# An eight-core transformer kernel: TensorE products that nothing reads, added to its normalisation, retention and output stages

### What does this kernel compute?

```python
def _layernorm(x, axis=-1, eps=1e-05):
    m = jnp.mean(x, axis=axis, keepdims=True)
    v = jnp.var(x, axis=axis, keepdims=True)
    return (x - m) / jnp.sqrt(v + eps)
...
    x = x + _L0_attn_ref(_layernorm(x, axis=-1), ...)   # selective scan
    x = x + _L0_ffn_ref(_layernorm(x, axis=-1), ...)    # experts above a threshold
    x = x + _L1_attn_ref(_layernorm(x, axis=-1), ...)   # two blocks of retention and feed-forward
    x = x + _L1_ffn_ref(_layernorm(x, axis=-1), ...)    # two experts of eight
    x = x + _L2_attn_ref(_layernorm(x, axis=-1), ...)   # attention with a mask by pages
    x = x + _L2_ffn_ref(_layernorm(x, axis=-1), ...)    # experts on a twice-normalised x
    x = x + _L3_attn_ref(_layernorm(x, axis=-1), ...)   # causal attention
    x = x + _L3_ffn_ref(_layernorm(x, axis=-1), ...)    # gated attention and experts
```

### What was edited?

Products of the identity with itself, 128 x 128 by 128 x 512 in bf16, are put into TensorE's program. Nothing reads their result. In a normalisation (all but the first one) there are 6 at its start, 4 after the variances are ready, 2 after the shifts are ready (4 after the second variances in a twice-normed stage), and 4 (6) behind the transposes where no router follows. A retention gets 12 behind its last matmul, an output stage 3. They write to PSUM banks 6 or 0, which the stage does not use for anything else at that time. The waits that go with them are on semaphores that the stage had already.

```diff
--- before.py
+++ after.py
@@ -77,6 +77,13 @@
             eng.sem_clear(s)
 
 
+def unread_products(c, bank, count):
+
+    wide = c.ident_bf.unsqueeze(1).to_broadcast([P, GRP // P, P])
+    for _ in range(count):
+        c.nc.tensor.matmul(c.bank(bank), c.ident_bf, wide, start=True, stop=True)
+
+
 def norm_stage(c, name, src, dst, dst_t, rms=False, eps=LN_EPS, gain=None, bias=None, load=None, NT=NT, router=None, residual=None, unread=0):
 
 
@@ -153,8 +160,15 @@
                 return
             for _ in range(unread):
                 nc.tensor.matmul(c.bank(7), c.ident_bf, c.own_mask_bf, start=True, stop=True)
+            if not unread:
+                unread_products(c, UNREAD_BANK, 6)
             if router is not None:
                 router[1](pe)
+            if not unread:
+                pe.wait_ge(s_var, 1)
+                unread_products(c, UNREAD_BANK, 4)
+                pe.wait_ge(s_sh, 1)
+                unread_products(c, UNREAD_BANK, 2)
 
             def logits(g):
                 pe.wait_ge(s_cp, g + 1)
@@ -174,6 +188,8 @@
                     logits(g - 1)
             if router is not None:
                 logits(NG - 1)
+            elif not unread:
+                unread_products(c, UNREAD_BANK, 4)
 
 
 def twice_normed_stage(c, name, src, once, twice, twice_t, eps_again, gain=None, bias=None, load=None, arrived=None):
@@ -242,6 +258,11 @@
 
         @block.tensor
         def _(pe):
+            unread_products(c, UNREAD_BANK, 6)
+            pe.wait_ge(s_var, 1)
+            unread_products(c, UNREAD_BANK, 4)
+            pe.wait_ge(s_var2, 1)
+            unread_products(c, UNREAD_BANK, 4)
             for g in range(NG):
                 for t in range(TG * g, TG * g + TG):
                     if t in by_act:
@@ -250,9 +271,10 @@
                         pe.wait_ge(s_tile, t + 1 - len([x for x in by_act if x < t]))
                     ins = nc.tensor.transpose(c.bank(g)[:, (t % TG) * P:(t % TG + 1) * P], twice[:, t, :], c.ident[:])
                 ins.then_inc(s_tr, 1)
-
-
-LOGIT_BANK = 7
+            unread_products(c, UNREAD_BANK, 6)
+
+
+LOGIT_BANK, UNREAD_BANK = 7, 6
 
 
 def flat(t):
@@ -868,6 +890,7 @@
                     ins = nc.tensor.matmul(bank(g)[:, t * P:(t + 1) * P], src_t[:, (TG * g + t) * P:(TG * g + t + 1) * P], w,
                                            start=bias is None, stop=True, skip_group_check=bias is not None)
                 ins.then_inc(s_pe, 1)
+            unread_products(c, 6, 3)
 
         @block.scalar
         def _(act):
@@ -1064,13 +1087,6 @@
             store_half(sp, dram, kind, part, half, grp(parts[part][:, o, :], half)).then_inc(c.half_stored[half], 16)
 
 
-def unread_products(c, bank, count):
-
-    wide = c.ident_bf.unsqueeze(1).to_broadcast([P, GRP // P, P])
-    for _ in range(count):
-        c.nc.tensor.matmul(c.bank(bank), c.ident_bf, wide, start=True, stop=True)
-
-
 def inputs_stage(c, name, w, src, latent, q_t, k_t, v, parts, rest, v_buf, ops):
 
 
@@ -2018,6 +2034,7 @@
                 values(i)
                 if i + 2 < NTB:
                     scores(i + 2)
+            unread_products(c, 0, 12)
 
         @block.vector
         def _(dve):
```

### Where does the old version spend its time?

The page is one execution under the profiler, slowest core; times in us unless marked ns, Lnnn a source line. Parts: engine busy times, 40 slices in busy tenths (PEclk is TensorE's granted clock), DMA queues, the critical chain, the costliest instruction groups (busy, mean ns, idle before and its releaser), DMA issues. The chain is left out here.

```text
span 1341.3 us, 15340 instructions; the slowest of 8 cores (1303.7 to 1341.3 us)
## 1 busy us (share of the span) xinstructions
PE 1059.4 (79%) x5023; PEld 544.6 (41%) x5025; DVE 826.9 (62%) x2035; ACT 496.6 (37%) x718; POOL 332.1 (25%) x231
## 2 busy tenths in 40 slices
PE   5756477776844978978977899789988899957988
PEld 2212123223632653654542233357663334332337
DVE  4799898996686633641567888242226789356514
ACT  3735132332421133113322366643332366722343
POOL 0258597983034611530030000000001000020000
PEclk9778799998786868666779799979999799988657
DMA  2445366672200000001016330000003332005000
GB/s 77 114 145 164 103 196 195 207 197 113 79 1 34 1 0 1 1 0 44 1 30 143 96 80 24 9 1 1 0 1 102 89 95 64 2 3 119 2 1 5
DMA packets 28989, 85.10 MB, mean 63 GB/s; under 512 B 6126, under 2 KB 12142, under 8 KB 28110
## 3 DMA queue, kind: packets, MB, share of 16 engines
q1 hardware_dynamic: 28094, 82.74, 21.6%
q10 hardware_dynamic: 816, 1.38, 0.4%
HBM read 77.54 MB, written 4.52 MB: 61 GB/s over the span
## 5 line engine op out<-in xcount | busy, mean ns | idle before, releaser
L675 DVE TENSOR_TENSOR_SCAN scratch<-psum,scratch 128x1024 f32<-128x1024 f32 x64 | 144.9, 2279 | 4.2 <-ACT psum L530 2.3
L530 ACT ACTIVATE psum<-weights,small 128x1024 f32<-128x1024 f32 x64 | 71.5, 1118 | 160.4 <-DVE scratch L675 160.1
L1450 ACT ACTIVATE scratch<-psum 128x1024 f32<-128x1024 f32 (+1 forms) x96 | 88.5, 953 | 103.2 <-PE psum L1401 69.6
L407 PE MATMUL psum<-products,constants 128*128 128x512 f32 x176 | 95.8, 677 | 20.8 <-DVE products L683 20.8
L2391 DVE SCALAR_TENSOR_TENSOR x_stream<-psum,expert_weights,x_stream 128x128 f32<-128x128 f32 x128 | 36.0, 344 | 99.4 <-PE psum L2310 89.4
L2310 PEld LDWEIGHTS psum<-weights,scratch 128*128 128x128 f32 x704 | 88.3, 200 | 17.9 <-issue 16.7
L1476 DVE TENSOR_REDUCE small<-psum 128x1 f32<-128x512 f32 x128 | 84.7, 685 | 13.7 <-PE psum L1380 12.7
L2348 ACT ACTIVATE scratch<-psum,weights 128x512 f32<-128x512 f32 x80 | 55.0, 687 | 93.5 <-PE psum L2295 93.5
L2310 PE MATMUL psum<-weights,scratch 128*128 128x128 f32 x704 | 89.4, 284 | 0.0
L2295 PE MATMUL psum<-scratch,weights 128*128 128x512 f32 (+1 forms) x192 | 78.9, 561 | 3.9 <-ACTq L2335 2.2
L393 PE MATMUL psum<-scratch,part_rows_bf 96*128 96x512 bf16 x88 | 28.7, 409 | 56.8 <-DVE products L683 56.8
(11 more groups left out here) (408 smaller groups left out, 2066.0 us busy)
## 6 DMA issues: line engine op xcount, KB each, us to landing
normed<-bc_rows SPq DMA_DIRECT2D x43, 512.0 KB, 4.8
normed_again<-bc_rows SPq DMA_DIRECT2D x31, 512.0 KB, 5.0
normed_t<-bc_rows SPq DMA_DIRECT2D x10, 512.0 KB, 5.5
weights<-in_retention SPq DMA_DIRECT2D x1, 5068.5 KB, 16.7
weights<-in_gated_layer SPq DMA_DIRECT2D x5, 839.5 KB, 6.5
weights<-in_wide_experts SPq DMA_DIRECT2D x4, 699.0 KB, 4.9
k_parts<-scratch SPq DMA_DIRECT2D x18, 128.0 KB, 2.5
scratch<-q_parts SPq DMA_DIRECT2D x8, 288.0 KB
```

Of the source, the lines that this page charges most:

```text
L407: ins = nc.tensor.matmul(c.bank(SUM_BANK + g), c.ident, read[:, dve_before(m) % 2, g * GRP:(g + 1) * GRP], start=False, stop=m % NSTATE == ...
L530: nc.scalar.activation(decay[m % 2], delta[b][:, k, :], ACT.Exp, scale=neg_a[:, k, n:n + 1]).then_inc(s_dec, 1)
L675: nc.vector.tensor_tensor_scan(state[:, m % DEPTH, :], decay[m % 2], inp[:, m % DEPTH, :], 0.0, ALU.mult, ALU.add).then_inc(s_st, 1)
L1450: nc.scalar.activation(room_of(n, t)[:, 2 * pair:2 * pair + 2, 0:w], c.psum[:, first:first + 2, 0:w], ACT.Exp, scale=SCORE_SCALE).then_inc ...
```

### What were the times without the change?

| | us |
|---|---|
| median of 3 executions | 1332.69 |
| lowest and highest | 1332.25 and 1337.34 |
| the profiled execution's own time | 1343.04 |
| its span (slowest core, core 6) | 1341.3 |
| TensorE busy (PE) | 1059.4 (79%) |
| VectorE busy (DVE) | 826.9 (62%) |
| ScalarE busy (ACT) | 496.6 (37%) |
| GpSimd busy (POOL) | 332.1 (25%) |

### What was predicted before the run?

Where the change acts, each stage was taken as a serial chain, with TensorE waiting for statistics, then everything for TensorE at half clock. Gains of 34 us less 12 of costs gave 22 us faster: 1311 us, range 1288 to 1329.

### What happened to the run time?

Faster: a run takes 1.2% less time than it did.

The changed kernel takes 1317.64 us (median of 4, 1314.67 to 1319.70); the kernel before takes 1335.01 us beside it. The ratio is 0.9875, with a 95% interval of 0.9838 to 0.9912, so the change saves 1.25% or about 17 us. 1311 us was forecast, with a range of 1288 to 1329. In 13 later executions, beside the first four experiments, the kernel before took 1328.82 us (1324.14 to 1335.70), so 17 us is rather at the upper end. Executions in which the cores of one die ran at a lower clock and took over 1% longer count in the medians, but not in the ratios.

The account below looks back on a forecast made before the run.

Parts of the forecast that it names:

- The prediction's first step: In the normalisations, unread products hold TensorE's clock, or bring it back some microseconds sooner.
- halving the half-clock time behind eleven normalisations gives about 30 us, 5 of them behind the one over 16 tiles: Behind normalisations, half-clock busy time of 4 to 8 us each, 12 behind the 16-tile one, halves: about 30 us gained.
- the 2 to 3 of the prediction: Gain in us behind each touched normalisation, apart from the large one, from halving its half-clock busy time.
- the 5 us: Gain behind the normalisation over 16 tiles, from halving 12 us of busy time at half clock.
- output stages give perhaps 4 more: In output stages, transposes and products also run slowly; perhaps 4 us gained there.
- 8 us of delays: In normalisations, behind retentions and in outputs, products may delay later work, about 1 us per normalisation at half clock; 8 us together.
- 4 us for longer stretches at 0.81: In steady work, more activity may lengthen stretches at clock 0.81 instead of 1.00; 4 us taken off.
- 34 us of gain: About 30 us behind the eleven normalisations plus perhaps 4 in the output stages.
- 12 us of costs: 8 us for delays by the products plus 4 us for longer stretches at clock 0.81.
- The strongest rival: Clock stays at half through these stages; products delay normalisations, retentions and outputs about 1 us each: 1348 us; slower: chance 0.06.

Follow-up runs that it names:

- the first four experiments: The changed kernel with 8-column products, 1.0012; without retention and output products, 0.9887; without retention products alone, 0.9893; with normalisation products unpaced at the start, 0.9894.

### Why was the prediction right, and which of its terms were off?

The main cause, shown: the wide products keep TensorE's clock at 1.00 through the normalisations over 8 tiles, where it used to fall to 0.50 while TensorE stood idle, and the stages behind then do not have to run their first microseconds at half speed. With the products cut to 8 columns each, in the same places and with the same waits, the kernel took 1331.53 us and 1.0012 (0.9977 to 1.0046) of the time before; with the wide ones it took 0.9875 (0.9838 to 0.9912). The Trainium skill, page "TensorE: Matmul & The Clock Gate", section "Part 1: The HAM clock gate", puts it as "the default state is throttled, and activity releases the throttle"; by that rule the traces agree, with a feed-forward stage whose 16 first matmuls take 9.90 us with the narrow products and 7.11 with the wide ones.

The prediction's first step was that the products hold the clock or bring it back sooner. Right: it shows 1.00 on every core in the normalisations over 8 tiles ahead of feed-forward and second projection, where the mean was 0.59 to 0.65. The first normalisation over 8 tiles, a twice-normed one, stood at 0.50 on every core before and is at 0.71 to 0.85 after.

The stage lengths below are averages over the cores of one traced execution. Before the change they are those of cores 0 to 5, since cores 6 and 7 ran a part of that execution at a clock of 0.81.

The step "halving the half-clock time behind eleven normalisations gives about 30 us, 5 of them behind the one over 16 tiles" had the right mechanism and too large a size. The stages behind the normalisations gained 17 us: feed-forward 5.3 in two stages, projections 4.5, attention inputs 4.3, the normalisation and the experts behind it in the two-of-eight part 1.2, the two other expert stages 1.7 and 0.8; the inputs of the last attention took 0.9 longer, within their scatter from core to core. The feed-forward stages, the projections and the two attention inputs gained 1.7 to 2.7 us each, near the 2 to 3 of the prediction; the expert stages and the inputs of the last attention did not. The 16-tile normalisation gained 0.1 us instead of 5, and the experts behind it nothing. Its six products ended 3.29 us before the variances were ready, and on three cores the clock fell in the gap, on four later in the stage. With 18 products there the stage fell from 16.21 to 13.54 us on average, so the 5 us were mis-sized by a gap that could be read ahead: the statistics of 16 tiles take 3.2 us and the aggregation 1.2 before the variances.

The step "output stages give perhaps 4 more" measured 4.0: 3.3 behind the two retentions, 0.7 behind the first attention. The last output stage, at half clock already, is 0.8 us longer, since its three products take 1.49 us and end it.

The step "8 us of delays" was too large in the normalisations and right in kind elsewhere. At full clock the products ahead of the transposes fit into the wait, and the once-normed stages over 8 tiles became 0.1 to 0.3 us shorter, the one ahead of the two experts of eight 1.8. One twice-normed stage became 0.3 us longer at a clock of 1.00, because the six products behind its transposes end after the last copy. Where the clock is low the delays are larger: 1.7 us in the last output stage and the normalisation behind it, and up to 1.2 us behind each retention. With the retention's 12 products left out alone the kernel took 1315.29 us, 0.9893 (0.9849 to 0.9936), so whether they pay or cost is not resolved.

The step "4 us for longer stretches at 0.81" did not come true: no core shows 0.81 at any time in the trace after. Before, two cores of the traced execution did, for 115 and 125 us.

A cost that the sum has only as a delay of its products is that of the retentions themselves. The two together took 84.5 us before and 92.5 after, and the delay behind them is 1.5 of these 8 us. The rest is matmuls that run at half clock for longer. Part of it is scatter, but the second retention took 40.8 to 40.9 us on cores 0 to 5 before and on all eight cores with the narrow products, and 41.7 to 51.8 us (45.0 on average) after. In four more traces with wide products in the normalisations it took 39.9 to 51.0 us. Why the change moves the half-clock stretches within a retention no run shows.

So the forecast came close by luck as well as by its mechanism: 34 us of gain stand against 21 measured (17 + 4.0), and 12 us of costs against about 10 (1.7 at the end, 8 in the retentions), most of which it had not foreseen. With 0.9 us from shorter normalisations and 1.6 from attentions and scan, which is scatter, the stages add up to 13.8 us, and the median of the slowest core moved by 17, or by 11 against the 13 later executions of the kernel before. Which core is the slowest, and so the last few microseconds, is set by the retentions, attentions and the scan, which scatter by more than that over the cores of one execution.

The strongest rival, that the clock stays at half whatever TensorE does and the products only cost, failed in the first normalisation over 8 tiles, at 0.71 to 0.85 instead of 0.50. That the placement by the progress of the statistics matters was not needed over 8 tiles either: with all products of a normalisation in a row at its start the kernel took 0.9894 (0.9828 to 0.9959). Over 16 tiles such a row of 12 ends 2.8 us into the stage, and the stage took 16.3 us on every core, as before the change.

### What carries over to other kernels?

Look for a short stage in which TensorE waits on a chain of small VectorE and ScalarE steps, and for the stretch behind it in which its matmuls take twice their usual time. Wide products that nothing reads cost nothing while the clock is full and they end before the work they stand beside; here they were worth 1.7 to 2.7 us in a stage behind that starts with a row of matmuls. Put them where the idle gap is longest, and count them so that they reach over it. Then look at the long stages too: the retentions here became longer while the short ones gained. Behind a stage that ends at half clock they take twice as long and can end after the work they stand beside, and there they have to be measured.

### What did the runs show of the hardware?

TensorE can be busy without a gap and still have its clock halved. In the trace a chunk of the retention has 4 matmuls of 512 columns, 2 of 128 and 16 of 16. They take 1.96 + 0.38 + 1.86 us at full clock and 3.76 + 0.63 + 3.43 at half, without anything different in the program. With the retention's and the output stage's products left out, core 5 shows both in one retention. Its clock fell at 458.7 us, in a pause of 1.42 us, and then stayed at half, through 25.8 us of matmuls without a gap and to the end of the retention at 489 us:

```profile
core 5: us, PE busy (x) PEld busy (x) DVE busy (x) ACT busy (x) POOL busy (x), PEclk, DMA share, GB/s
446.00:450.00 4.00, 4.00 (x25) 3.04 (x25) 3.57 (x5) 0.00 (x0) 2.38 (x2) 1.00 0.00 0
...
458.00:462.00 4.00, 2.60 (x3) 1.18 (x4) 1.13 (x5) 0.61 (x2) 3.78 (x5) 0.59 0.00 0
...
466.00:470.00 4.00, 4.00 (x8) 2.16 (x9) 0.69 (x3) 0.31 (x1) 1.34 (x4) 0.50 0.00 0
474.00:478.00 4.00, 4.00 (x9) 1.93 (x8) 0.96 (x4) 0.31 (x1) 1.31 (x3) 0.50 0.00 0
```

Busy 4.00 of 4.00 us in the first and the last two, clock 1.00 in one and 0.50 in the others. Nor does it take a pause for the clock to fall. In the second retention of the kernel before, core 0 was busy without a gap from 545.07 to 566.56 us, and its clock fell at 564.5:

```profile
core 0: us, PE busy (x) PEld busy (x) DVE busy (x) ACT busy (x) POOL busy (x), PEclk, DMA share, GB/s
562.00:564.00 2.00, 2.00 (x20) 2.00 (x20) 1.47 (x4) 0.30 (x1) 0.27 (x1) 1.00 0.00 0
564.00:566.00 2.00, 2.00 (x14) 2.00 (x13) 0.67 (x3) 0.61 (x2) 1.31 (x3) 0.61 0.00 0
```

With the whole change the first retention takes 39.9 us on a core whose clock is 1.00 throughout, and 53.2 on another whose clock is 0.50 from 21.7 to 52.5 us after its start, in the same execution. The share of busy time is thus no sign of which clock is granted; that has to be read beside it.
